# A recommender tower: field transposes once a tile, and every operand load of layer 1 read from one copy in DRAM

**Trace summary.** The page is one execution under the profiler, slowest core; times in us unless marked ns, Lnnn a source line. Parts: engine busy times, 40 slices in busy tenths (PEclk is TensorE's granted clock), DMA queues, the critical chain, the costliest instruction groups (busy, mean ns, idle before and its releaser), DMA issues.

```text
span 2333.2 us, 44072 instructions
## 1 busy us (share of the span) xinstructions
PE 2194.5 (94%) x9008; PEld 1654.7 (71%) x9008; DVE 2035.6 (87%) x5496; ACT 1801.6 (77%) x6415; POOL 1033.6 (44%) x929
## 2 busy tenths in 40 slices
PE   0689999999999999999999999999999999999999
PEld 0467777777777777777777777777777777777766
DVE  1389999999999999999999999999999999999992
ACT  0368888878888887888788888878887888888784
POOL 7524545354454545444454445445444444544110
PEclk9999999999999999999999999999999999999999
DMA  3467777777777777777777777777777777777650
GB/s 89 109 148 167 167 153 166 166 156 156 165 168 157 157 167 167 149 167 166 159 153 169 167 151 163 167 165 149 169 159 162 153 169 169 150 165 167 136 103 1
DMA packets 142322, 355.19 MB, mean 152 GB/s; under 512 B 30557, under 2 KB 41737, under 8 KB 141241
## 3 DMA queue, kind: packets, MB, share of 16 engines
q0 software_dynamic: 57664, 206.71, 47.8%
q1 hardware_dynamic: 84374, 146.58, 21.8%
q10 hardware_dynamic: 84, 0.14, 0.0%
HBM read 124.88 MB, written 8.66 MB: 57 GB/s over the span
## 4 chain that ended last, share of the span: by engine, by line
PE 78%; DVE 12%; issue 4%; POOL 2%; SPq 1%; DMA 1%; DVEq 1%; ACT 0%; ACTq 0%
PE parts L925 20%; PE parts L926 20%; PE parts L927 20%; PE x_sum L889 14%; DVE lanes L809 5%; POOL rows L401 2%; DVE p_sum L676 1%; DVE folded L706 1%; DVE relu_sum L714 1%; PE turned L873 1%; DVE pairs L643 1%; DMA other<-spread_from 1%; PE parts L956 1%; PE x_sum L882 1%; PE parts L958 1%
## 5 line engine op out<-in xcount | busy, mean ns | idle before, releaser
L925 PE MATMUL parts<-w_high,x_high 128*128 128x512 f32 (+1 forms) x2560 | 1156.9, 452 | 57.0 <-DVE lanes L809 53.1
L548 ACT ACTIVATE lanes<-parts,act_fields 128x128 f32<-128x128 f32 x3072 | 880.1, 399 | 279.3 <-PE parts L927 275.8
L809 DVE SCALAR_TENSOR_TENSOR lanes<-parts,dve_fields,lanes 128x128 f32<-128x128 f32 x3328 | 948.0, 341 | 132.5 <-PE parts L927 124.7
L926 PE MATMUL parts<-w_low,x_high 128*128 128x512 f32 (+1 forms) x2560 | 990.6, 387 | 0.0
L927 PE MATMUL parts<-w_high,x_low 128*128 128x512 f32 (+1 forms) x2560 | 990.4, 387 | 0.0
L548 ACT ACTIVATE scaled<-parts,act_fields 128x128 f32<-128x128 f32 x3072 | 848.6, 409 | 125.6 <-PE parts L927 123.4
L401 POOL DMA_INDIRECT rows<-tbl,idx x650 | 780.4, 1201 | 200.7 <-issue 199.4
L429 POOL DMA_DIRECT2D lanes<-scaled x256 | 248.0, 969 | 1007.9 <-ACT scaled L548 982.4
L925 PEld LDWEIGHTS parts<-w_high,x_high 128*128 128x128 f32 x2560 | 481.9, 188 | 266.1 <-DVE lanes L809 117.7
L926 PEld LDWEIGHTS parts<-w_low,x_high 128*128 128x128 f32 x2560 | 482.7, 189 | 170.7 <-issue 90.8
L927 PEld LDWEIGHTS parts<-w_high,x_low 128*128 128x128 f32 x2560 | 481.3, 188 | 96.7
(11 more groups left out here) (101 smaller groups left out, 670.3 us busy)
## 6 DMA issues: line engine op xcount, KB each, us to landing
lanes<-scaled POOLq DMA_DIRECT2D x256, 768.0 KB, 6.4
other<-spread_from SPq DMA_DIRECT2D x384, 234.0 KB
one<-spread_from SPq DMA_DIRECT2D x64, 234.0 KB
rows<-tbl,idx POOLq DMA_INDIRECT x650
spread_from<-fields_t SPq DMA_DIRECT2D x64, 132.0 KB
other<-spread_from SPq DMA_DIRECT2D x64, 88.0 KB
rest<-rest SPq DMA_DIRECT2D x63, 70.0 KB
rest<-rest_low SPq DMA_DIRECT2D x63, 70.0 KB
```

The source lines that it names most:

```text
L548: last_one = nc.scalar.activation(into, parts[:, g % BANKS, S2 * j:S2 * (j + 1)], ACT.Copy, scale=act_fields[:, m, i:i + 1])
L809: nc.vector.scalar_tensor_tensor(out=into, in0=part, scalar=scale, in1=into if made else b2_rows[:], op0=ALU.mult, op1=ALU.add).then_inc(t ...
L925: nc.tensor.matmul(into, high, w2_high[:, w], start=True, stop=False)
L926: nc.tensor.matmul(into, high, w2_low[:, w], start=False, stop=False)
```

**Timings so far.**

- time, median of 3 runs: 2334.82 us (2330.69 to 2337.01)
- the profiled execution: its own time, its span: 2335.02 us, 2333.2 us
- mean granted TensorE clock: 0.994
- PE (TensorE matmul) busy: 2194.5 us, 94%
- DVE (VectorE) busy: 2035.6 us, 87%
- ACT (ScalarE) busy: 1801.6 us, 77%
- POOL (GpSimd) busy: 1033.6 us, 44%
- load queue q1: 146.58 MB, 21.8% of 16 engines
- GpSimd's queue q0: 206.71 MB, 47.8% of 16 engines

**Computes.**

```python
e = stack([tbl_f[ids[:, f]] for f in 39 fields], axis=1)      # [2048, 39, 16]
def cin(x0, xk, W, b):
    return relu(einsum('bhd,bmd,shm->bsd', xk, x0, W) + b)
x1 = cin(e, e, W1, b1)          # W1: [128, 39, 39]
x2 = cin(e, x1, W2, b2)         # W2: [128, 128, 39]
h = concat([x1.sum(-1), x2.sum(-1), dense_ctx], axis=1)
h = relu(h @ W_top1 + b_top1); h = relu(h @ W_top2 + b_top2)
y = h @ W_top3
```

**Modification.** The gathered fields of a tile are seen as one matrix of 128 x 624 and turned in five transposes at `(2, 9)` of the tile's second quarter. ScalarE copies the result in two instructions to an SBUF tile of five blocks. SyncE writes it to DRAM in four DMAs as `[field, dimension, sample]`, 39 rows of fields and the first 17 again behind them. The loads of all four quarters, the rest operands too, read from there. A quarter has two `one` operands and three `other` operands (each pair of them makes one of the six chunks), two small loads for the last rows of `one`, one for those of `other`, and eight rest loads, which are now issued after the others. The loads of a quarter wait for the products of the quarter two before it; where DRAM is written again, SyncE first waits for the loads of the tile before.

```diff
 
 
 SHIFTS = FIELDS // 2 + 1
+ONES, OTHERS = 2, 3
+CHUNKS = ONES * OTHERS
 CHUNK_SHIFTS = 3
-CHUNKS = SHIFTS // CHUNK_SHIFTS
 SHIFTED = CHUNK_SHIFTS * FIELDS
 EXTRA = P - SHIFTED
+EXTRA_OTHERS = 2
 K18, K19 = SHIFTS - 2, SHIFTS - 1
-EXTRA_PARTNERS = sorted([K18, K19, FIELDS - K18, FIELDS - K19])
-
-
-REST_RUNS = [(m, (m + k) % FIELDS, n)
-             for k in (K18, K19)
-             for m, n in ((EXTRA, FIELDS - k - EXTRA), (FIELDS - k + EXTRA, k - EXTRA))]
+
+
+REST_RUNS = [(EXTRA + 1, (EXTRA + 1 + K18) % FIELDS, FIELDS - K18 - EXTRA - 1),
+             (FIELDS - K18 + EXTRA, EXTRA, K18 - EXTRA + 1),
+             (EXTRA, EXTRA + K19, FIELDS - K19 - EXTRA + 1),
+             (FIELDS - K18 + EXTRA, EXTRA + 1, K18 - EXTRA)]
 REST_PAIRS = sum(n for _, _, n in REST_RUNS)
 REST = REST_PAIRS + 1
 REST_ROWS = 3 * REST
-XFIELDS = 66
+WRAPPED = ONES * OTHERS * CHUNK_SHIFTS - 1
+SPREAD_ROWS = FIELDS + WRAPPED
+FLAT = FIELDS * DIM
+BLOCKS_T = -(-FLAT // P)
+LAST_ROWS = FLAT - P * (BLOCKS_T - 1)
+OUT_DMAS = 4
 
 
 GROUP = 4
@@ -117,11 +124,20 @@
     return {**two_ahead, **first_places}.get(here)
 
 
+def one_first(i):
+    return ONES - 1 - i
+
+
+def other_first(j, shift):
+    return 1 + CHUNKS * shift + ONES * j
+
+
 def chunk_runs(c):
 
-    runs = [(i, CHUNK_SHIFTS, 0, CHUNK_SHIFTS * c + i, FIELDS) for i in range(CHUNK_SHIFTS)]
-    if c < len(EXTRA_PARTNERS):
-        runs.append((SHIFTED, 1, 0, EXTRA_PARTNERS[c], EXTRA))
+    i, j = c % ONES, c // ONES
+    runs = [(u, CHUNK_SHIFTS, one_first(i), other_first(j, u), FIELDS) for u in range(CHUNK_SHIFTS)]
+    if j < EXTRA_OTHERS:
+        runs.append((SHIFTED, 1, one_first(i), other_first(j, CHUNK_SHIFTS), EXTRA))
     return runs
 
 
@@ -152,12 +168,13 @@
         ids_all = sb("ids_all", [P, TILES + 1, FIELDS], i32)
         idx = sb("idx", [P, FIELDS], i32)
         rows = sb("rows", [P, FIELDS, DIM])
-        fields = sb("fields", [P, XFIELDS, DIM])
+        fields = sb("fields", [P, FIELDS, DIM])
         act_fields = sb("act_fields", [P, FIELDS, DIM])
         dve_fields = sb("dve_fields", [P, FIELDS, DIM])
-        fields_t = sb("fields_t", [XFIELDS, 2, QCOLS])
-        one = sb("one", [P, 2, QCOLS], f32r)[:].bitcast(f32)
-        other = sb("other", [P, 2, CHUNKS, QCOLS], f32r)[:].bitcast(f32)
+        fields_t = sb("fields_t", [P, BLOCKS_T, P])
+        one = sb("one", [P, 2, ONES, QCOLS], f32r)[:].bitcast(f32)
+        other = sb("other", [P, 2, OTHERS, QCOLS], f32r)[:].bitcast(f32)
+        dense3 = sb("dense3", [3 * DENSE, BATCH], f32r)
         rest_one = sb("rest_one", [REST, 2, QCOLS])
         rest_other = sb("rest_other", [REST, 2, QCOLS])
         pairs = sb("pairs", [P, CHUNKS, QCOLS])
...
@@ -318,41 +339,81 @@
             sp.dma_start(bt1_sb[:], bt1).then_inc(top_loaded, 16)
             sp.dma_start(bt2_sb[:], bt2).then_inc(top_loaded, 16)
 
-            def spread_rest(p):
-
-                row = 0
-                for m, partner, n in REST_RUNS:
-                    sp.dma_start(rest_one[row:row + n, p, :], fields_t[m:m + n, p, :]).then_inc(rest_spread[p], 16)
-                    sp.dma_start(rest_other[row:row + n, p, :],
-                                 fields_t[partner:partner + n, p, :]).then_inc(rest_spread[p], 16)
-                    row += n
-
-            def from_dram(p, first, *steps):
-
-                row = spread_from[p, first:first + 1, :]
-                return bass.AP(tensor=row.tensor, offset=row.offset, ap=[*steps, [1, QCOLS]])
-
-            def spread_fields(t, q):
-
-
-
-                sp.wait_ge(fields_t_kept, t * QUARTERS + (q + 1))
+            def from_dram(q, first, *steps):
+
+                at = spread_from[first:first + 1, QDIMS * q:QDIMS * q + 1, :]
+                return bass.AP(tensor=at.tensor, offset=at.offset, ap=[*steps, [1, QCOLS]])
+
+            def write_fields(t):
+
+                sp.wait_ge(fields_t_kept, t + 1)
+                rows_out = spread_from.rearrange("f d b -> (f d) b")
+                whole = BLOCKS_T - 1
+                sp.dma_start(rows_out[0:P * whole, :].rearrange("(k p) b -> p k b", p=P),
+                             fields_t[:, 0:whole, :]).then_inc(fields_out, 16)
+                sp.dma_start(rows_out[P * whole:FLAT, :], fields_t[0:LAST_ROWS, whole, :]).then_inc(fields_out, 16)
+                again, more = divmod(WRAPPED * DIM, P)
+                sp.dma_start(rows_out[FLAT:FLAT + P * again, :].rearrange("(k p) b -> p k b", p=P),
+                             fields_t[:, 0:again, :]).then_inc(fields_out, 16)
+                sp.dma_start(rows_out[FLAT + P * again:FLAT + P * again + more, :],
+                             fields_t[0:more, again, :]).then_inc(fields_out, 16)
+
+            def wait_spread_read(t):
+
+                turns = t * (QUARTERS // 2) + QUARTERS // 2
+                for i in range(ONES):
+                    sp.wait_ge(one_spread[1][i], turns * (2 * 16))
+                    sp.sem_inc(spread_read)
+                for j in range(OTHERS):
+                    sp.wait_ge(other_spread[1][j], turns * 16)
+                    sp.sem_inc(spread_read)
+                sp.wait_ge(extra_spread[1], turns * 16)
+                sp.sem_inc(spread_read)
+                sp.wait_ge(rest_spread[1], turns * REST_COPIES)
+                sp.sem_inc(spread_read)
+
+            def spread_fields(t, q, nth=None):
+
                 p = q % 2
-
-                sp.dma_start(spread_from[p], fields_t[:, p, :]).then_inc(fields_out[p], 16)
-                spread_rest(p)
-                sp.wait_ge(fields_out[p], t * (16 * QUARTERS // 2) + 16 * (q // 2 + 1))
-
-                sp.dma_start(one[0:SHIFTED, p, :], from_dram(p, 0, [QCOLS, FIELDS], [0, CHUNK_SHIFTS])).then_inc(one_spread[p], 16)
-                sp.dma_start(one[SHIFTED:P, p, :], from_dram(p, 0, [QCOLS, EXTRA])).then_inc(one_spread[p], 16)
-
-                sp.dma_start(other[SHIFTED:P, p, 0:len(EXTRA_PARTNERS), :],
-                             from_dram(p, EXTRA_PARTNERS[0], [QCOLS, EXTRA], [QCOLS, len(EXTRA_PARTNERS)])
-                             ).then_inc(one_spread[p], 16)
-                for c in range(CHUNKS):
-                    sp.dma_start(other[0:SHIFTED, p, c, :],
-                                 from_dram(p, CHUNK_SHIFTS * c, [QCOLS, FIELDS], [QCOLS, CHUNK_SHIFTS])
-                                 ).then_inc(other_spread[p][c], 16)
+                row = DIM * P
+                sp.wait_ge(fields_out, t * (16 * OUT_DMAS) + 16 * OUT_DMAS)
+                sp.sem_inc(spread_begun)
+                if nth not in (0, 1):
+
+                    sp.wait_ge(pairs_made, t * (QUARTERS * CHUNKS) + CHUNKS * (q - 1))
+                    sp.sem_inc(spread_begun)
+                    sp.wait_ge(rest_made, t * QUARTERS + (q - 1))
+                    sp.sem_inc(spread_begun)
+
+                def spread_rest():
+                    at = 0
+                    for m, partner, n in REST_RUNS:
+                        sp.dma_start(rest_one[at:at + n, p, :], from_dram(q, m, [row, n])).then_inc(rest_spread[p], 16)
+                        sp.dma_start(rest_other[at:at + n, p, :],
+                                     from_dram(q, partner, [row, n])).then_inc(rest_spread[p], 16)
+                        at += n
+
+                def spread_one(i):
+                    sp.dma_start(one[0:SHIFTED, p, i, :],
+                                 from_dram(q, one_first(i), [row, FIELDS], [0, CHUNK_SHIFTS])
+                                 ).then_inc(one_spread[p][i], 16)
+                    sp.dma_start(one[SHIFTED:P, p, i, :],
+                                 from_dram(q, one_first(i), [row, EXTRA])).then_inc(one_spread[p][i], 16)
+
+                def spread_other(j):
+                    sp.dma_start(other[0:SHIFTED, p, j, :],
+                                 from_dram(q, other_first(j, 0), [row, FIELDS], [CHUNKS * row, CHUNK_SHIFTS])
+                                 ).then_inc(other_spread[p][j], 16)
+
+                spread_one(0)
+                sp.dma_start(other[SHIFTED:P, p, 0:EXTRA_OTHERS, :],
+                             from_dram(q, other_first(0, CHUNK_SHIFTS), [row, EXTRA], [ONES * row, EXTRA_OTHERS])
+                             ).then_inc(extra_spread[p], 16)
+                spread_other(0)
+                spread_one(1)
+                spread_other(1)
+                spread_other(2)
+                spread_rest()
 
             def copy_rest(quarter):
 
@@ -366,17 +427,22 @@
             sp.dma_start(w1_rest_bits[2 * REST:REST_ROWS, :], w1_rest_bits[0:REST, :]).then_inc(w1_rest_copied, 16)
 
             sp.wait_ge(ones_made, 2)
+            write_fields(0)
             for quarter in range(AHEAD):
-                if quarter == 2:
-                    copy_rest(1)
-                spread_fields(0, quarter)
+                spread_fields(0, quarter, nth=quarter)
+            copy_rest(1)
 
             def tile(t, last=False):
                 for q in range(QUARTERS):
```

(102 more changed lines are left out.)

**Predicted.** The prediction took TensorE to set the pace, with little slack in VectorE. From 2335 us it took 19 for transposes and added 75 for late rest loads: 2391, so forecast 2390 us, range 2310 to 2440 us.

**Outcome.** Run time went up by 8.1%.

| | before | after |
|---|---|---|
| time, median | 2332.76 us (4 runs, 2328.82 to 2337.01) | 2521.49 us (4 runs, 2520.18 to 2526.47) |
| ratio, 95% interval | | 1.0811 (1.0789 to 1.0833): slower |
| profiled execution, span | 2335.02, 2333.2 us | 2526.47, 2524.6 us |
| mean granted TensorE clock | 0.994 | 0.970 |
| DVE waits for rest operands | 10.1 us | 272.4 us |

What follows compares the result with a forecast made beforehand.

Steps and rivals of the forecast that it cites:

- What bounds the kernel: In steady state TensorE sets the pace, waiting only 32.0 us over 1,540 us, always for VectorE's reads of the product banks.
- The transposes: Five transposes a tile in place of sixteen remove 1.2 us of TensorE time, about 19 us over 16 tiles.
- The time to issue: First quarter of each tile, load queue: four writes 4 us, their landing 3, eight larger loads 7.9, rest loads 7.8.
- The landing: Rest loads land 2 us after issue, some 8.5 us late in the first quarter, 1.5 us in second and third.
- Which the banks absorb: Banks absorb the 1.5 us lateness in second and third quarters; of the first's 8.5 us, 5 are lost, 75 us total.
- The head: At the head, rest last costs some 5 us and earlier loads for the third quarter give about as much back.

**Why the prediction had the direction right and the size wrong.**

The main cause of the 189 us is the order of the loads: the eight small loads of the rest operands are issued behind eight larger loads, and in the first quarter of a tile behind four writes too, while VectorE takes the rest operands before any other of the quarter. With those eight loads moved back to the front, and all else of the change kept, the kernel took 2295.7 us instead of 2521.5, faster than the kernel before (2333.2).

**What bounds the kernel.** The prediction said TensorE, waiting only for VectorE's reads of the banks, and little slack in VectorE. The first part held: with eleven of sixteen transposes left out of the kernel before, it took 2318.5 us, 15 us less.

**The transposes.** Predicted 19 us; that run measured 1.11 us a tile, against 1.2 predicted, and 15 us in all. A sound term.

**The time to issue.** For the first quarter of a tile the prediction had 4 + 3 us for the writes and their landing, 7.9 for the eight larger loads, 7.8 for the rest loads. One such quarter in the trace has 6.9, 7.5 and 5.9 us; over all tiles but the first two the rest loads of the first quarter take 7.1 us (median). These terms held.

**The landing, the first mis-sized term.** The prediction gave the last rest load 2 us to land, from the end of its issue. By the records of the DMA semaphores in the trace, from the third tile on, it was 4.7 us in the first quarters (median; 4.1 to 7.1). With the rest loads in front it was 2.8 us (2.0 to 3.0). In the kernel before it had already been 5.4 us in the first quarters and 2.4 to 3.6 us (medians) in the others, so the 2 us could have been checked. So the long wait was 10.7 us and not 8.5, and the short ones 3.1 us and not 1.5.

Why they land so late is only in part known. The rest loads, 14 to 20 KB each, are issued behind about 1.2 MB of larger loads. The Trainium skill, page "DMA: Bandwidth & Descriptors", section "Queues, rings and completion order", says that each DMA engine takes the descriptors of a ring in ring order, though a later one may finish its write first. The trace agrees as far as it goes: the last of the larger loads had landed at 1364.7 us and the last rest load at 1369.3. But that is 4.6 us in which no larger load was left in front. GpSimd's transfer of 768 KB, issued at 1358.0, landed at 1368.7, beside the rest loads; no run moved it, so its share stays open. The same page's section "Anatomy of one DMA — SWDGE (gpsimd) path" puts the fixed part of one DMA from GpSimd at about 2 us. On SyncE's queue here the 8 KB write landed after 2.7 us and the 256 KB write after 4.6 us, both more than that.

**"Which the banks absorb", the step that failed.** The prediction held that the lead of TensorE over VectorE, some five banks or 4 us, makes the waits of the second and third quarters cost nothing and leaves 5 of 8.5 us in the first: 75 us in all. The runs show that hardly anything is absorbed. With the rest loads last in the first quarter only, the kernel took 2465.5 us: 11.0 us a tile more than with all of them first, for a wait of 10.7 us, so the long wait was paid whole. The waits of the other two quarters, 6.1 us a tile, cost 4.1 us a tile or 56 us in all, two thirds of their length. In 15 tiles that makes 165 + 61 us where 75 + 0 were forecast.

TensorE did run on for 4.2 us when VectorE stopped, as forecast. But after the wait it had to let VectorE empty a bank first, and started 2.1 us behind it: of 10.8 us, 8.65 us of standing were left. TensorE sets the pace, so what it stands is lost. From 560 to 2100 us it stood 143.7 us in the changed kernel, 13.9 us a tile, and 33.8 us with the rest loads first, 2.9 us a tile: 11.0 of the 15.1 us that the order costs. The lower clock adds to it. After the wait above, TensorE ran seven matmuls at 1.2 GHz (granted clock 0.50), 0.20 us more each, about 1.4 us. The clock fell in this way behind each long wait, for 7 to 15 matmuls, which at 0.20 us each is 1.4 to 3 us (an estimate). About 2 us of the 15.1 are not accounted for. The Trainium skill, page "TensorE: Matmul & The Clock Gate", Part 1, says that the clock is passed at full or at half rate by how busy the array has been; the trace agrees, with 1.00 before the gap and 0.50 behind it.

**The head.** Predicted: about even, 5 us lost by the order and as much given back. In the changed kernel VectorE waits 19.6 us for its first rest operands and not 9.6. Against this the loads of the third quarter no longer stand behind the copies of the second quarter's rest products, and a wait of 11.3 us for the third quarter's first `other` operand goes away, as does one of 4.3 us for the first quarter's. The fourth rest product comes at 148.7 us in the kernel before, at 137.1 us in the changed kernel and at 133.3 us with the rest loads first. So the order cost 3.8 us here, as forecast, but the rest of the change gave back 15.4 us and not 5.

**The sum.** Predicted 75 us for the waits less 19 for the transposes. Measured: the order costs 226 us (2521.5 less 2295.7), nearly all of it the 15.1 us a tile; what else the change does gains 38 us (2333.2 to 2295.7), 15.4 us of it at the head and 1.2 us a tile, of which the transposes explain 1.1.

What stays open: how far the lower clock costs time of its own, since VectorE was busy without a break while it lasted (4.00 of 4.00 us) and no run changed the clock alone; and what delays the last rest loads.

**What to carry to other kernels.**

When loads move within a queue, list for each consumer the place in its stream where it takes them and the time at which the last of them lands behind all that is ahead, not the issue time plus a fixed latency; put what is taken first in front. Do not take a wait as absorbed because there are buffers between the waiting engine and the one that sets the pace. Here VectorE was busy for 87% of the span beside 94% for TensorE, with five banks between them, and its waits reached TensorE by two thirds (3.1 us each) or whole (10.7 us). A change that loses 8% may hold a gain, here 1.6%, that one moved line frees.

**What the runs showed of the hardware that was not expected.**

SyncE took more than twice as long to issue a small load from SBUF as one from DRAM. At the head of the run the first eight rest loads from SBUF took 0.64 to 0.76 us each to issue, in the kernel before, and those of the same sizes (14 to 20 KB) from DRAM 0.28 to 0.34 us, in the kernel with the rest loads first. The two kernels also keep the source in different layouts, so that the memory alone is the reason is not shown. The timelines of SyncE, first of the kernel before, then of the kernel with the rest loads first:

```profile
63.13 0.76 SPq L325 DMA_DIRECT2D rest_one<-fields_t  x1
63.94 0.73 SPq L326 DMA_DIRECT2D rest_other<-fields_t  x1
```

```profile
66.62 0.28 SPq L391 DMA_DIRECT2D rest_one<-spread_from  x1
66.95 0.31 SPq L392 DMA_DIRECT2D rest_other<-spread_from  x1
```

In the busy part of the run both kinds rise at times, to 1.53 us from SBUF (kernel before, at 1217.38) and to 1.35 us from DRAM (changed kernel, at 1432.57).
